# Cross-attention with layer norm: probabilities, key row and scaled v kept in PSUM, and the low half of v subtracted on VectorE

## What was changed

The keyed scores and the probabilities are written in place into the bank of the scores (for the batch before the last into g's bank). The row w_row, by which the key bias is made, stays in the context bank ctx_ps, and each later context transpose waits for the key bias. v is scaled in place in v_ps; ScalarE takes its high half from there, right after the probabilities' high half, and VectorE subtracts the low half, which GpSimd did before from SBUF. v_part has four buffers instead of two. In slot 1 the three values of v (batches 0, 1, 2) pass through the one bank one after the other.

```diff
-        w_ps = v_ps[0:M, 0:L]
+        w_row = ctx_ps[0:M, LC * M:LC * M + L + 1]
+        def softmax_bank(b):
+            return g_ps if isinstance(b, int) and b == B - 2 else s_ps
 # TensorE
             def turn_ctx(b, k, r):
+                if is_in(b, 2, B):
+                    pe.wait_ge(key_done, max(b, 3) if isinstance(b, int) else b)
             def context_v(b, k):
-                if is_in(b, 1, B):
-                    pe.wait_ge(v_copied, b)
                 if is_in(b, 3, B):
                     pe.wait_ge(y_done, RJ * (b - 3) + 3)
+                elif b >= 1:
+                    pe.wait_ge(v_low, b)
 # product(b, k, j)
                 if j == 2 and is_in(b, 0, B - 2):
-                    pe.wait_ge(v_copied, b + 3)
+                    pe.wait_ge(v_low, b + 3)
 # TensorE, slot B - 1, ahead of its scores
-                    pe.wait_ge(probs_done, s)
+                    pe.wait_ge(least_done, s)
 # ScalarE
-                    if is_in(b, 2, B):
-                        act.wait_ge(pv_done, RJ * (b - 1))
-                    act.activation(v_part[:, parity, HIGH], v_scaled[:, parity], ACT.Copy).then_inc(v_high, 1)
-                if is_in(s, 2, B):
-                    v_to_high(s, k % 2)
+                    act.activation(v_part[:, k % RING, HIGH], v_ps[0:M, :], ACT.Copy).then_inc(v_high, 1)
-                    act.activation(probs[:], s_keyed[:], ACT.Exp, bias=s_least[:], scale=-1.0,
+                    act.activation(softmax_bank(b)[0:M, :], softmax_bank(b)[0:M, :], ACT.Exp, bias=s_least[:], scale=-1.0,
-                    act.activation(prob_part[:, HIGH], probs[:], ACT.Copy, scale=s_by[:]).then_inc(prob_high, 1)
+                    act.activation(prob_part[:, HIGH], softmax_bank(b)[0:M, :], ACT.Copy, scale=s_by[:]).then_inc(prob_high, 1)
                     probs_to_high(s - 1)
                 if is_slot(s, 1):
                     v_to_high(0, 0)
+                elif is_in(s, 2, B - 1):
+                    v_to_high(s + 1, k + 1)
                 ...
                 if is_slot(s, 1):
                     v_to_high(1, 1)
+                    copy_g(2, 2)
+                    v_to_high(2, 2)
 # VectorE
-            dve.tensor_copy(w_row[:, 0:L], w_ps).then_inc(w_row_done, 1)
+            dve.tensor_copy(w_row[:, L:L + 1], d_col[0:M, :]).then_inc(w_row_done, 1)
-            def copy_v(b, k):
+            def scale_v(b):
                 dve.wait_ge(v_done, b + 1)
-                if is_in(b, 2, B):
-                    dve.wait_ge(v_low, b - 1)
-                dve.scalar_tensor_tensor(v_scaled[:, k % 2], v_ps[0:M, :], onto_v[0:M, :], bv_scaled[0:M, :],
+                dve.scalar_tensor_tensor(v_ps[0:M, :], v_ps[0:M, :], onto_v[0:M, :], bv_scaled[0:M, :],
                                          ALU.mult, ALU.add).then_inc(v_copied, 1)
+            def v_to_low(b, k):
+                dve.wait_ge(v_high, b + 1)
+                dve.tensor_tensor(v_part[:, k % RING, LOW], v_ps[0:M, :], v_part[:, k % RING, HIGH], ALU.subtract)\
+                    .then_inc(v_low, 1)
-                    dve.tensor_scalar(s_keyed[:], s_ps[0:M, :], c_key[:, kb], None, ALU.add, ALU.min,
+                    dve.tensor_scalar(softmax_bank(b)[0:M, :], s_ps[0:M, :], c_key[:, kb], None, ALU.add, ALU.min,
-                    dve.scalar_tensor_tensor(prob_part[:, LOW], probs[:], s_by[:], prob_part[:, HIGH],
+                    dve.scalar_tensor_tensor(prob_part[:, LOW], softmax_bank(b)[0:M, :], s_by[:], prob_part[:, HIGH],
                 if is_slot(s, 1):
-                    copy_v(0, 0)
+                    scale_v(0)
                 if is_in(s, 1, B):
                     softmax_scale(s - 1)
                 if is_slot(s, 1):
                     ctx_to_low(2, 2)
-                    copy_v(1, 1)
                     dve.wait_ge(norm_in, 2 * 16)
                 if is_in(s, 2, B - 1):
-                    copy_v(s + 1, k + 1)
+                    scale_v(s + 1)
                 if is_in(s, 1, B):
                     probs_to_low(s - 1)
                 if is_slot(s, 1):
-                    copy_v(2, 2)
+                    v_to_low(0, 0)
+                    scale_v(1)
+                    v_to_low(1, 1)
+                    scale_v(2)
+                    v_to_low(2, 2)
+                if is_in(s, 2, B - 1):
+                    v_to_low(s + 1, k + 1)
                 ...
 # GpSimd
-                if is_in(s, 0, B):
-                    pool.wait_ge(v_high, s + 1)
-                    pool.tensor_tensor(v_part[:, k % 2, LOW], v_scaled[:, k % 2], v_part[:, k % 2, HIGH],
-                                       ALU.subtract).then_inc(v_low, 1)
```

More of the change, by code:

```diff
@@ L73, in cross_attention @@
     SCALE = float(E) ** -0.5
-    assert T == RJ * P and E == EC * P and L == LC * P and M <= P and EC * M + 1 <= 512
+    assert T == RJ * P and E == EC * P and L == LC * P and M <= P and EC * M + 1 <= 512 and LC * M + L + 1 <= 512
     assert LAST_POOL_J[-TAIL:] == (1, 1) and TAIL == 2 and B % 2 == 0
@@ L109, in cross_attention @@
         w_diag = sb("w_diag", [P, LC, P])
-        w_row = sb("w_row", [M, L + 1])
         key_junk = sb("key_junk", [M, RING, L + 1])
@@ L130, in cross_attention @@
         c_key = sb("c_key", [M, RING, 1])
-        probs = sb("probs", [M, T])
         prob_part = sb("prob_part", [M, 2, T], F16)
-        v_scaled = sb("v_scaled", [M, 2, E])
-        v_part = sb("v_part", [M, 2, 2, E], F16)
-        s_keyed = sb("s_keyed", [M, T])
+        v_part = sb("v_part", [M, RING, 2, E], F16)
         s_least = sb("s_least", [M, 1])
@@ L413, in product @@
                         pe.wait_ge(prob_low, b + 1)
-                    mm = pe.matmul(banks[j], prob_part[:, of_p, j * P:(j + 1) * P], v_part[:, k % 2, of_v, :],
+                    mm = pe.matmul(banks[j], prob_part[:, of_p, j * P:(j + 1) * P], v_part[:, k % RING, of_v, :],
                                    start=(n == 0), stop=(n == len(PASSES) - 1))
@@ L439, in _ @@
             for c in range(LC):
-                mm = pe.matmul(w_ps[:, c * P:(c + 1) * P], ones[:], w_diag[:, c, :], start=True, stop=True)
+                mm = pe.matmul(w_row[:, c * P:(c + 1) * P], ones[:], w_diag[:, c, :], start=True, stop=True)
             mm.then_inc(w_spread, 1)
@@ L493, in slot @@
                     pe.wait_ge(prob_high, s)
-                    product(s - 1, k + 1, 0)
-                    product(s - 1, k + 1, 1)
-                    product(s - 1, k + 1, 2)
+                    product(s - 1, k - 1, 0)
+                    product(s - 1, k - 1, 1)
+                    product(s - 1, k - 1, 2)
                 if is_in(s, 0, B - 2):
@@ L499, in slot @@
                 if last:
-                    product(s - 1, k + 1, 3)
+                    product(s - 1, k - 1, 3)
                 if main and not is_slot(s, B - 1):
@@ L578, in slot, with v_to_high @@
                 main = is_in(s, 1, B)
-                def v_to_high(b, parity):
+                def v_to_high(b, k):
                     act.wait_ge(v_copied, b + 1)
-                    if is_in(b, 2, B):
-                        act.wait_ge(pv_done, RJ * (b - 1))
-                    act.activation(v_part[:, parity, HIGH], v_scaled[:, parity], ACT.Copy).then_inc(v_high, 1)
-                if is_in(s, 2, B):
-                    v_to_high(s, k % 2)
+                    act.activation(v_part[:, k % RING, HIGH], v_ps[0:M, :], ACT.Copy).then_inc(v_high, 1)
                 if main:
@@ L633, in slot @@
                     v_to_high(1, 1)
+                    copy_g(2, 2)
+                    v_to_high(2, 2)
                 if is_in(s, 1, B - 2):
                     ctx_to_high(s + 2, k + 2)
-                if is_in(s, 0, B - 1):
+                if is_in(s, 0, B - 1) and not is_slot(s, 1):
                     copy_g(s + 1, k + 1)
@@ L684, in _ @@
                     .then_inc(w_diag_done, 1)
-            dve.tensor_copy(w_row[:, L:L + 1], d_col[0:M, :])
             dve.wait_ge(wq_in[0], 16)
@@ L761, in key_bias @@
                 dve.wait_ge(ctx_loaded[k], 16 * (r + 1))
-                dve.scalar_tensor_tensor(key_junk[:, k], ctx_nat[:, k], 1.0, w_row[:], ALU.mult, ALU.mult,
+                dve.scalar_tensor_tensor(key_junk[:, k], ctx_nat[:, k], 1.0, w_row, ALU.mult, ALU.mult,
                                          accum_out=c_key[:, k]).then_inc(key_done, 1)
@@ L785, in softmax_bias @@
                     dve.wait_ge(scores_done, b + 1)
-                    dve.tensor_scalar(s_keyed[:], s_ps[0:M, :], c_key[:, kb], None, ALU.add, ALU.min,
+                    if softmax_bank(b) is g_ps:
+                        dve.wait_ge(g_copied, EC * B)
+                    dve.tensor_scalar(softmax_bank(b)[0:M, :], s_ps[0:M, :], c_key[:, kb], None, ALU.add, ALU.min,
                                       accum_out=s_least[:]).then_inc(least_done, 1)
```

## What the kernel has to compute

```python
q = x @ Wq + bq                 # x: (16, 512, 512)
k = ctx @ Wk + bk               # ctx: (16, 120, 256)
v = ctx @ Wv + bv
w = softmax(q @ k.T / sqrt(512), axis=tokens)
y = w @ v + x
out = (y - mean(y)) * rsqrt(var(y) + 1e-6) * gamma + beta
```

## The kernel as it stood

| | before |
|---|---|
| time, median of 3 runs | 234.28 us (234.02 to 236.08) |
| profiled execution, its time / span | 234.56 us / 232.8 us |
| granted TensorE clock, mean | 0.963 |
| busy TensorE / VectorE / ScalarE / GpSimd | 193.9 / 194.1 / 164.0 / 171.0 us |
| HBM traffic | 41.04 MB, 176 GB/s |

### One profiled run, no edit

One profiled execution on the slowest core, in us unless ns is written; L12 is line 12 of the kernel. 1 busy time (PEld: TensorE's weight loads), 2 busy tenths in 40 slices (PEclk: granted clock), 3 DMA queues, 4 the chain that ended last, 5 costly groups with the idle time before them and its releaser, 6 DMA issues.

```text
span 232.8 us, 4178 instructions
## 1 busy us (share of the span) xinstructions
PE 193.9 (83%) x1168; PEld 118.6 (51%) x1168; DVE 194.1 (83%) x436; ACT 164.0 (70%) x343; POOL 171.0 (73%) x164
## 2 busy tenths in 40 slices
PE   4788699999899999896998989998989898995100
PEld 4644557474647475554464747474747473542000
DVE  0472875888999997969999998999999999688993
ACT  2525669487878979678797978797979799773510
POOL 1000002269998999999999998999999989894791
PEclk9999999999999999999999999999999999997755
DMA  6999966004545545455455454555554440404044
GB/s 150 297 211 301 355 239 222 3 1 180 203 182 201 184 181 203 182 201 200 181 193 188 184 198 180 201 195 187 187 195 180 180 182 0 183 1 180 0 180 180
DMA packets 11914, 41.04 MB, mean 176 GB/s; under 512 B 1022, under 2 KB 5886, under 8 KB 8062
## 3 DMA queue, kind: packets, MB, share of 16 engines
q1 hardware_dynamic: 11614, 40.37, 49.7%
q10 hardware_dynamic: 288, 0.52, 1.2%
HBM read 24.12 MB, written 16.78 MB: 176 GB/s over the span
## 4 chain that ended last, share of the span: by engine, by line
DVE 24%; issue 22%; POOL 18%; ACT 12%; PE 12%; DMA 7%; DVEq 2%; SPq 1%; POOLq 0%; ACTq 0%
DMA obuf<-in_ctx 7%; DVE xbuf L829 7%; POOL obuf L955 6%; POOL obuf L949 6%; PE s_ps L422 5%; DVE key_junk L762 4%; ACT probs L595 3%; DVE obuf L818 3%; POOL rstd L982 3%; ACT prob_part L601 3%; ACT xT L551 2%; DVE stats L842 2%; POOL v_part L942 2%; PE g_ps L392 2%; DVE prob_part L797 2%
## 5 line engine op out<-in xcount | busy, mean ns | idle before, releaser
L949 POOL TENSOR_TENSOR obuf<-obuf,gamma_all 128x512 f32<-128x512 f32 x44 | 64.7, 1495 | 3.5 <-ACT obuf L614 3.5
L422 PE MATMUL s_ps<-xT,gT 128*120 128x512 f32 x128 | 57.7, 593 | 0.0
L955 POOL TENSOR_TENSOR obuf<-obuf,beta_all 128x1536 f32<-128x1536 f32 (+1 forms) x16 | 52.4, 3275 | 1.2
L414 PE MATMUL pv_ps<-v_part,prob_part 120*128 120x512 f16 x135 | 36.0, 381 | 9.4 <-DVE xbuf L829 4.4
L605 ACT ACTIVATE square_junk<-xbuf,neg_mean 128x512 f32<-128x512 f32 x36 | 25.7, 716 | 18.2 <-DVE neg_mean L837 18.2
L614 ACT ACTIVATE obuf<-xbuf,shift,rstd 128x512 f32<-128x512 f32 x44 | 32.7, 803 | 6.2 <-POOL shift L987 6.0
L422 PEld LDWEIGHTS s_ps<-xT,gT 128*120 128x120 f32 x128 | 23.2, 183 | 26.1 <-issue 19.8
L400 PEld LDWEIGHTS xT_ps<-ident,xbuf 128*128 128x128 f32 x256 | 29.6, 141 | 12.7 <-issue 8.8
L551 ACT ACTIVATE xT<-xT_ps 128x512 f32<-128x512 f32 x64 | 34.2, 585 | 2.2 <-PE xT_ps L400 2.2
L400 PE MATMUL xT_ps<-ident,xbuf 128*128 128x128 f32 x256 | 33.4, 274 | 2.2 <-DMA xbuf<-in_x 1.1
L829 DVE SCALAR_TENSOR_TENSOR xbuf<-pv_ps,back_y,xbuf 128x512 f32<-128x512 f32 x45 | 32.3, 739 | 0.1
(11 more groups left out here) (114 smaller groups left out, 261.8 us busy)
## 6 DMA issues: line engine op xcount, KB each, us to landing
xbuf<-in_x SPq DMA_DIRECT2D x16, 1024.0 KB, 4.8
out<-obuf SPq DMA_DIRECT2D x14, 1024.0 KB, 4.2
out<-obuf SPq DMA_DIRECT2D x8, 256.0 KB, 2.5
ctx_nat<-in_ctx SPq DMA_DIRECT2D x16, 120.0 KB, 4.2
obuf<-in_ctx SPq DMA_DIRECT2D x2, 960.0 KB, 15.2
wq_nat<-in_L_xattn_Wq SPq DMA_DIRECT2D x2, 512.0 KB, 8.9
wk_nat<-in_L_xattn_Wk SPq DMA_DIRECT2D x1, 512.0 KB, 5.8
wv<-in_L_xattn_Wv SPq DMA_DIRECT2D x1, 512.0 KB, 13.9
```

The lines of the kernel that those rows point to most:

```text
L414: mm = pe.matmul(banks[j], prob_part[:, of_p, j * P:(j + 1) * P], v_part[:, k % 2, of_v, :], start=(n == 0), stop=(n == len(PASSES) - 1))
L422: mm = pe.matmul(s_ps[0:M, :], gT[:, k % 2, e, :], xT[:, e, :], start=(e == 0), stop=(e == EC - 1))
L949: pool.tensor_tensor(obuf[:, k % 2, j, :], obuf[:, k % 2, j, :], gamma_all[:], ALU.mult)\
L955: done = pool.tensor_tensor(obuf[:, k % 2, 0:share, :], obuf[:, k % 2, 0:share, :], beta_all[:].unsqueeze(1).broadcast_to([P, share, E]), ...
```

## A guess before measuring

No engine alone was taken as the limit: VectorE, GpSimd and the loop from softmax to the next scores run about level, 11.7 us a batch. Sum: 234.3 + 6.7 - 5.3 - 2.9 = 232.8 us, range 228.5 to 238.

## Measured

Change in run time: -2.8%.

The changed kernel takes 228.39 us (median of 4 runs, 227.83 to 228.96), the kernel before, measured beside it, 235.11 us (234.02 to 236.08): ratio 0.972, 95% interval 0.965 to 0.978, faster by 2.8%. The forecast was 232.8 us with a range from 228.5, so the gain is larger than the range allowed, by 0.1 us.

What follows compares the result with a forecast made beforehand.

Steps and rivals of the forecast that it cites:

- Prologue: While the pipeline fills: batch 1's v product waits for batch 0's low half, so scores begin about 6.7 us later.
- Steady batches: Steady loop: shorter split and key product, less contention for GpSimd; 11.3 instead of 11.7 us, over 13 periods minus 5.3 us.
- GpSimd's low half filled a time in which it would have waited: Steady loop: GpSimd loses 1.16 us of work, but would have waited about 0.95 us for ScalarE's first normalised tile.
- Tail: Last split, held 3.78 us during GpSimd's beta addition, takes 0.75 us with its operand in PSUM: minus 2.9 us.
- The stated way to the other side: Steady loops gain only 0.1 us each, held by ScalarE's order and VectorE's added operation; prologue paid in full: 236.9 us.

## Looking back

### Why the time fell by more than was forecast

The kernel is 2.8% faster, 228.4 against 235.1 us, mainly because VectorE's operations with two SBUF operands no longer meet GpSimd's. The split of the probabilities (VectorE's subtraction of their low half) went from 1.24 to 0.75 us, the key product (context times w_row, for the key bias) from 0.97 to 0.41, the rescale of the fourth normalised tile from 1.58 to 0.74. With that a steady batch takes 10.91 instead of 11.60 us (13 periods: -8.95 us), and the last two batches lose 4.1 us. Against that stand 8.1 us in slot 1 of the pipeline, where three values of v now pass one PSUM bank one after the other. Keeping only the softmax and the key row in PSUM, with v as before, gave 225.5 us, better than the whole change; changing only v gave 241.6 us, slower than before. So most of the gain is the softmax's (0.49 of the 0.69 us a period, 2.7 of the 4.1 us at the end), and the handling of v cost more in the prologue than it earned.

- Prologue, forecast +6.7 us: slot 1, the first pass in which three values of v go through one PSUM bank, grew by 8.1. The order was read rightly (v of one batch must be out of the bank before the next one's product), and with TensorE kept busy in the gap slot 1 grew by 6.0. The term missed the clock: TensorE stood for 4.06 us, was then granted 0.50, and this cost 2.1 us. That the term as a whole came out close (the scores began 7.3 us later) is in part luck: slot 1 also began 0.8 us earlier, which was not forecast. With slot 1's v sent through SBUF again slot 1 had its old length, and the kernel took 220.5 us, 7.9 less.
- Steady batches, forecast 11.3 instead of 11.7 us and -5.3 us in all: measured 10.91 instead of 11.60, and -8.95. This is the step that failed, by size: the gain of a batch, said to come mainly by less contention between VectorE and GpSimd, was put at 0.4 us and was 0.69. The forecast added up the split, the key product and the low half to 0.65 us less on VectorE. By the means these three come to 0.36, since it took one split of 1.61 us where the mean was 1.24. It left out the rescale, an operation that the change doesn't touch: 0.84 us less, more than those three together. The mean of the rescale had been 1.58 us, though the same operation took 0.74 at best in that trace; it fell because it now starts while GpSimd waits for ScalarE's first tile. And it gave no size to GpSimd's side of the relief: along GpSimd the gamma products, the power for rstd and the addition of beta took 0.71 us less a batch, and two small operations 0.40 more.
- "GpSimd's low half filled a time in which it would have waited" (about 0.95 us): right. GpSimd now waits 1.09 us on average for ScalarE's first normalised tile, where it had subtracted for 1.27 us, and leaving the low half out of the kernel before moved the wait into its place. But that this hole would be worth something to VectorE was not seen: that run, with the softmax still in SBUF, had a period of 11.13 us.
- Tail, forecast -2.9 us: the split fell from 3.78 to 0.74 us, TensorE's wait of 3.01 us was gone, and the last two batches lost 4.1 us. For the softmax alone the forecast held: with v as before the last two batches lost 2.7 us, with only the probabilities in PSUM 3.1. In both of these kernels TensorE's wait was gone too. The granted clock of 0.58 that had followed that wait for 4.1 us was gone as well, so the recovered clock is within these 2.7 and 3.1 us and doesn't explain the rest. The other 1.4 us came with the handling of v, which the forecast gave nothing here; which of its operations they belong to stays open.
- The stated way to the other side, only 0.1 us gained per period because of ScalarE's longer order and VectorE's added operation, did not come: 0.69 us were gained. It is near to what happened with v changed alone, where the period rose by 0.1 to 11.70 us. (Its terms add up to 236.8 us, not 236.9, and 13 gains of 0.4 us to 5.2, not 5.3; neither matters.)

The Trainium skill's "SBUF — State Buffer", section "Who interferes with whom", says that a VectorE instruction with two SBUF inputs contends with a GpSimd instruction that reads SBUF, that whichever starts first keeps the shared ports for its whole length, and that VectorE with at most one SBUF input, outside its two-port modes, doesn't contend. The traces agree: with one operand in PSUM the split took 0.74 us in the middle of a beta addition of 3.47 us; with both in SBUF it took 3.78 us and ended 0.5 us behind that addition. By that page the rescale (two SBUF inputs) should have been listed with the split and the key product in the forecast; and its length should have been taken as a matter of when it starts.

What is open: no run separates how much of the 0.69 us a period goes through VectorE's loop and how much through GpSimd's, since each shortens with the other. The rows alone point to GpSimd: in the steady batches they show no wait of it that VectorE ended, and its own operations and its one wait add up to 0.56 of the 0.69 us, while VectorE was relieved of 1.2 us a batch and spent 0.57 of them waiting for ScalarE. The share of the key row (0.12 us a period between two kernels) lies within the spread of the times. With its operands in PSUM ScalarE's exponential also got shorter by 0.06 us and its high half of the probabilities by 0.03; what these give was not separated from the relief.

### What to carry to other kernels

List all operations of VectorE that read two operands from SBUF while GpSimd works, also those that the change leaves alone, and compare each one's mean with its shortest. The difference is what relief can give that engine; the period gets less (0.69 of 1.2 us here), so add up the other engine's loop as well. A hole on GpSimd gave as much here as an operand in PSUM (0.47 and 0.49 us), and the two together gave less than their sum. When a buffer is shared in place, count separately what the chain of its first uses costs while the pipeline fills. Here nothing later took it up, and after TensorE had stood for 4.06 us, the work behind the wait ran at a granted clock of 0.50.

### What the runs showed of the hardware that was not expected

- One GpSimd addition over 1536 columns (3.43 us) held a VectorE operation of 0.75 us for 3 us more. The same operation with its input in PSUM ran beside it without any loss.
- An operation that isn't edited can change by a factor of two when its start moves by a tenth of a microsecond: the rescale took 0.74 us where it began 0.1 us ahead of the gamma product (GpSimd's low half left out), and 1.84 where it began together with it (only v changed).
- The softmax in place in PSUM cost VectorE and ScalarE nothing to speak of: the minimum over the scores took 0.76 instead of 0.75 us, its accumulator read 0.14 instead of 0.08, and the exponential 0.66 instead of 0.72.
- After 4.06 us (in slot 1 of the changed kernel), 3.01 us (at the end of the kernel before) and 2.70 us (at the end of the same kernel with GpSimd's low half left out) without a matmul TensorE had a granted clock of 0.5 to 0.6 over the 4 us that followed.
